# A gate exponential placed earlier in ScalarE's order, and products without readers in TensorE's closing stage

**Profiler page.** One profiled execution on the slowest core, in us unless ns is written; L12 is line 12 of the kernel. 1 busy time (PEld: TensorE's weight loads), 2 busy tenths in 40 slices (PEclk: granted clock), 3 DMA queues, 4 the chain that ended last, 5 costly groups with the idle time before them and its releaser, 6 DMA issues. The chain is left out here.

```text
span 1470.6 us, 23646 instructions
## 1 busy us (share of the span) xinstructions
PE 1384.9 (94%) x7384; PEld 907.5 (62%) x7384; DVE 1075.6 (73%) x1739; ACT 977.2 (66%) x2068; POOL 787.7 (54%) x643
## 2 busy tenths in 40 slices
PE   6799999999999997996999999899998999999995
PEld 2578777877778773543555545555556855556663
DVE  4576666677667677586999988799896666565555
ACT  6777777776777762498998949799891334544442
POOL 5578787877787873202998940498894100000001
PEclk9899999999999999997999999999999999999997
DMA  7111011101011102001000000300001200000000
GB/s 275 35 36 36 29 36 36 36 29 35 30 36 36 36 8 71 2 0 64 1 1 1 1 0 1 132 0 1 1 1 38 86 1 1 1 1 1 1 0 29
DMA packets 19629, 42.75 MB, mean 29 GB/s; under 512 B 4604, under 2 KB 7876, under 8 KB 18788
## 3 DMA queue, kind: packets, MB, share of 16 engines
q1 hardware_dynamic: 19556, 41.83, 8.5%
HBM read 40.58 MB, written 1.05 MB: 28 GB/s over the span
## 5 line engine op out<-in xcount | busy, mean ns | idle before, releaser
L851 POOL TENSOR_TENSOR m2h_G<-m2h_G,m_cb 128x768 f32<-128x768 f32 x128 | 233.6, 1825 | 76.9 <-ACT m2h_G L893 76.8
L1053 DVE SCALAR_TENSOR_TENSOR m2h_conv<-m2h_ps_x,m_vec,m2h_conv 128x506 f32<-128x506 f32 (+2 forms) x192 | 143.1, 745 | 113.1 <-ACT m2h_conv L903 104.8
L893 ACT ACTIVATE m2h_G<-m2h_ps_diff,m_minus_cum_tok 128x256 f32<-128x256 f32 (+1 forms) x512 | 173.8, 423 | 31.1 <-PE m2h_ps_diff L969 30.6
L1694 POOL TENSOR_TENSOR fmr_state<-fmr_state,fmr_c_row 128x512 f32<-128x512 f32 x128 | 159.6, 1275 | 25.2 <-DVE fmr_state L1755 25.2
L1694 POOL TENSOR_TENSOR bmr_state<-bmr_state,bmr_c_row 128x512 f32<-128x512 f32 x128 | 159.7, 1277 | 24.5 <-DVE bmr_state L1755 24.5
L2364 POOL TENSOR_SCALAR rah_var_eps<-rah_mean_var 128x2 f32<-128x2 f32 x8 | 1.8, 230 | 278.3 <-DVE rah_mean_var L2678 278.3
L1814 PE MATMUL bmr_ps_y<-bmr_state,ident 128*128 128x512 f32 x256 | 127.6, 598 | 0.2
L1814 PE MATMUL fmr_ps_y<-fmr_state,ident 128*128 128x512 f32 x256 | 126.5, 594 | 0.2
L936 PE MATMUL m2h_ps_out<-m_wo,m2h_hidden 128*128 (+1 forms) x512 | 121.0, 379 | 0.1
L1755 DVE TENSOR_TENSOR_SCAN fmr_state<-fmr_decay,fmr_ps_inp 128x512 f32<-128x512 f32 x96 | 110.2, 1200 | 11.8 <-PE fmr_ps_inp L1802 8.7
L1755 DVE TENSOR_TENSOR_SCAN bmr_state<-bmr_decay,bmr_ps_inp 128x512 f32<-128x512 f32 x96 | 110.3, 1200 | 10.2 <-PE bmr_ps_inp L1802 6.2
(11 more groups left out here) (400 smaller groups left out, 3532.1 us busy)
## 6 DMA issues: line engine op xcount, KB each, us to landing
m_w<-in_m_w SPq DMA_DIRECT2D x64, 256.0 KB, 2.5
raw_w<-in_ra_w SPq DMA_DIRECT2D x8, 768.0 KB, 5.6
m_wo<-in_m_wo SPq DMA_DIRECT2D x1, 4096.0 KB, 16.9
m2s_factors<-in_L_ffn_factors SPq DMA_DIRECT2D x1, 2048.0 KB, 7.8
raw_w_r<-in_ra_w_r SPq DMA_DIRECT2D x8, 176.0 KB, 3.3
x_feat<-in_x_feat SPq DMA_DIRECT2D x1, 1024.0 KB, 5.1
x_tok<-in_x_tok SPq DMA_DIRECT2D x1, 1024.0 KB, 20.7
bm_w_xz<-in_fm_w_xz SPq DMA_DIRECT2D x1, 1024.0 KB, 5.6
```

Of the source, the lines that this page charges most:

```text
L851: pool.tensor_tensor(G[:, q, b, :, :], G[:, q, b, :, :], chip.m2_cb[:, 2 * half + b, :].unsqueeze(1).to_broadcast([P, 2, M2_BLOCKS]), ALU. ...
L893: e = act.activation(G[:, q, b, h, lo:hi], ps_diff[:, n % 2, lo:hi], ACT.Exp, bias=chip.m2_minus_cum_tok[:, 4 * half + 2 * b + j, h, bass. ...
L1053: m = dve.scalar_tensor_tensor(out=out, in0=ps_x[:, :].rearrange("p (b t) -> p b t", b=2)[:, :, 0:SEQ - back], scalar=chip.m2_vec[:, bass. ...
L1694: pool.tensor_tensor(state[:, j, :], state[:, j, :], c_row[:, S % 2, :], ALU.mult).then_inc(read_ready, 1)
```

**Timings so far.**

- median of three runs: 1471.35 us (1469.23 to 1472.22)
- the profiled execution, its time and its span: 1472.43 us, 1470.6 us
- TensorE busy over the span: 1384.9 us (94%)
- VectorE, ScalarE, GpSimd busy: 1075.6, 977.2, 787.7 us
- mean granted TensorE clock: 0.976
- TensorE busy in 1440 to 1445, 1445 to 1450, 1450 to 1455, 1455 to 1460 us: 3.68, 3.93, 1.88, 1.45 of 5 us

**Computes.**

```python
x = _layernorm(x + _L1_xattn_ref(x, ctx_512, ...), axis=-1)
...
score = cont.sum(axis=-1)
gate = jax.nn.sigmoid(imp_slope[None, :, None] * (score - imp_center[None, :, None]))
sel_scale = gate.max(axis=1)[..., None]
sel_idx = gate.argmax(axis=1)
...
mod_x_bias = ETA * (bias + degen_up)
return (1.0 - sel_scale) * x + sel_scale * mod_x_bias
...
x = _layernorm(x + _L1_ffn_ref(x, ...), axis=-1)
```

**Patch.** The exponential of the first half's gate goes from behind the attention's last copies to a place inside the last step but one. In TensorE's list 28 products of a 128x128 weight with 512 columns are added in three groups, of 4, 16 and 8. They write the bank ps_q[0], which nobody reads before it is written anew. The wait for the additions of the attention output (out_read, 8) moves up ahead of the first group, and a wait for the second half's scores is put ahead of the third.

```diff
--- before.py
+++ after.py
@@ -2418,6 +2418,11 @@
                                 m = pe.matmul(bank[:, h, 0:EX_WIDE], x_feat[:, k, t * P:(t + 1) * P], weights[:, k, :],
                                               start=(k == 0), stop=(k == KD - 1))
                             m.then_inc(proj_made, 1)
+
+                    def keep_busy(count):
+
+                        for _ in range(count):
+                            pe.matmul(ps_q[0][:, :], M_parts[0][:, 0, 0, 0:P], x_parts[0][:, 0, 0:512], start=True, stop=True)
 
                     def turn_picked(half, bank):
                         pe.wait_ge(pick_ready, half + 1)
@@ -2575,13 +2580,17 @@
                     turn_picked(0, flat(ps_s[0][:, :, :]))
                     expert_out(0, ps_s[1])
                     expert_out(1, ps_s[0])
+                    pe.wait_ge(out_read, 8)
+                    keep_busy(4)
                     pe.wait_ge(t_kept, 4 * STEPS)
                     turn_x(2, flat(ps_t[:, :, :]))
                     pe.wait_ge(c_kept, STEPS)
                     turn_x(3, ps_c[:, :])
-                    pe.wait_ge(out_read, 8)
                     expert_project(2, in_two(ps_z[:, :]))
                     expert_project(3, ps_o)
+                    keep_busy(16)
+                    pe.wait_ge(scored_ex, 2)
+                    keep_busy(8)
                     turn_picked(1, ps_q[0])
                     expert_out(2, in_two(ps_q[1][:, :]))
                     expert_out(3, ps_t)
@@ -2651,9 +2660,10 @@
                             act.activation(zq[:, :], ps_z[:, :], ACT.Copy).then_inc(zq_kept, 1)
                         if p == STEPS - 1:
                             write_feat(1, ps_o[:, :, :])
+                        if p == STEPS:
+                            gate_exps(0)
                         if back:
                             keep_turned(p - 1, 1, 0)
-                    gate_exps(0)
                     keep_picked(0, ps_s[0][:, :, :].rearrange("p a b -> p (a b)"))
                     shrink_x(0)
                     write_feat(2, ps_t[:, :, :])
```

**Forecast.** The closing stage was taken as one chain of waits alternating between VectorE, TensorE and ScalarE. Gains of 1.1, 0.4 to 2.2, 0.4 and about 1 us sum to 2.9 to 4.7; 3.3 taken, giving 1468.0 us, range 1465.6 to 1470.4.

**After the run.** New time over old: 0.9975, so close to no change.

The changed kernel takes 1468.86 us (median of 22 runs, 1466.05 to 1472.34) where the kernel before takes 1472.23 us beside it (22 runs). The ratio is 0.9975 with a 95% interval of 0.9967 to 0.9983, that is 3.7 us less (2.5 to 4.9 us: one minus the ratio, times 1472.23). The profiled execution took 1469.36 us with a span of 1467.6 us.

What follows compares the result with a forecast made beforehand.

Steps and rivals of the forecast that it cites:

- The order of the first gate: Closing stage: with the exponential earlier, VectorE chooses experts in its 6.56 us idle time and additions end about 1.2 us earlier; 1.1 us.
- Transposition and projection of the second half at full clock: TensorE from 1445 on: full instead of half clock saves 0.4 to 2.2 us, part hidden by VectorE's statistics and copies.
- The last transposition: TensorE after the 5.99 us pause: the transposition, 1.07 us before, gains 0.4 us.
- the first output product: End of the closing stage: the first product of the expert output gains about 1 us.
- the clock may recover only after the projection has begun: TensorE's clock in the closing stage: possible late recovery, given as reason to take 3.3 us from 2.9 to 4.7 us.
- The strongest way to the slower side: Clock stays half, added products take some 0.48 us each, 24 end at about 1462; kernel 1475 us; slower by over 0.2%: 0.07.

**Why the prediction came true in the main, and which of its sizes were off.**

The kernel got 3.4 us faster by the medians (1472.23 to 1468.86) and 3.7 us by the ratio of 0.9975 (0.9967 to 0.9983). I had forecast 1468.0 us, 3.3 us less than the 1471.35 us known then. That the forecast lies so near is partly luck: the whole kernel's saving is known to about 1.2 us either way, the 1471.35 us came from three runs, and one deduction in the sum was not needed. The main cause is TensorE's clock: the added products, which nobody reads, keep it at full speed through the closing stage. That stage, from ScalarE's last copy of the attention's context to the last scaling of the output norm, shrank from 27.98 to 24.10 us in the profiled executions. With the products alone and the exponential at its old place it took 25.19 us; with the exponential moved and no products, 26.17 us. The whole kernels with one part alone cannot be told apart (2.1 us less, 0.7 to 3.4, and 2.2 us less, 0.7 to 3.5), so this ranking is read from one trace of each.

- **The order of the first gate: right, and in size.** I had said that VectorE's choice of experts for the first half of the tokens would fall into the 6.56 us in which it waited for ScalarE's exponential, and that the additions of the attention output would end 1.2 us earlier, worth 1.1 us. Beside the start of the stage the last addition ended 1.19 us earlier, and putting the exponential back cost 25.19 - 24.10 = 1.09 us.
- **Transposition and projection of the second half at full clock: right in direction, with a wide term.** I gave 0.4 to 2.2 us, since VectorE's statistics would hide part. A projection fell from 2.03 to 1.09 us, and the second half's scores began 2.45 us earlier in the stage, 1.36 us of it beyond the order's 1.09. TensorE saved over 1.8 us on the two projections alone; the rest was hidden behind VectorE and GpSimd, as the changed kernel's chain of waits shows.
- **The last transposition (0.4 us) and the first output product (1 us): right.** The transposition fell from 1.07 to 0.63 us. The product fell from 2.08 to 1.13 us, and VectorE's addition after it came 0.94 us earlier still; there it waits for ScalarE now.
- **The step that missed: "the clock may recover only after the projection has begun".** The four gains of the sum (the order, transposition and projection, the last transposition, the first output product) came to 2.9 to 4.7 us, and for a late recovery I took 3.3 us, near the low end. In the changed kernel's trace the clock did not fall at all until TensorE's last work was done: 1.00 in every stretch from 1440 to 1460 us. Measured, the four come to 1.09 + 1.36 + 0.44 + 0.94 = 3.83 us of the 3.88 us measured in the stage.
- **The strongest way to the slower side did not occur.** It needed the clock to stay at half while 24 products ran. Even with the first four products taken out, where the clock did fall near 1445 us, it was back for the second projection, and 24 products took 5.85 us, inside the pause. That stage took 24.76 us. What the products would take if the clock were still at half when they begin, no run shows.

What each group holds, in the stage: with the exponential moved it took 26.17 us without products, 25.57 us with the first four, 24.76 us with the last 24 and 24.10 us with all 28. So the first four, which bridge the pause ahead of the transposition of x, were worth 0.60 or 0.66 us, and the last 24, which bridge the long pause while VectorE scores and picks, 1.41 or 1.47 us. These two add up. The order and the products do not: the order was worth 1.81 us without products and 1.09 us with them. In the kernel without products the moved exponential went with full clock for the second projection too (1.09 us for 2.02), which the products give in any case.

TensorE's granted clock was at 0.50 or 1.00 in these traces: 0.50 behind the pauses, and 1.00 throughout where all the products filled them. The Trainium skill says on its page "TensorE: Matmul & The Clock Gate", section "What's actually happening": "the default state is throttled, and activity releases the throttle". The traces agree: the stretch from 1445 to 1450 us had 0.53 in the kernel before and 1.00 with the products, and one projection took 2.03 and 1.09 us. The price of the added products was 3.89 us for 16 and 5.85 us for 24, or 0.24 us each, as the prediction had it; from start to start it is (3.89 - 0.39) / 15 = 0.23 us, with 0.39 us for one product by itself. In the same page's section "Back-to-back issue gap" the spacing of an isolated product at full clock is its columns / 2.4 plus 2.5 ns, by which an estimate for 512 columns is 0.216 us; for a stream of weight loads and products, which this is, the section has about 0.131 us. Measured, 0.23 us is near the first (8% above it) and far above the second.

One thing stays open. With the exponential moved and only the first four products the profiled stage saved 2.41 us, but the whole kernel only 1.0 us (-0.1 to 2.4). The profiled execution was the fastest of its twelve (1465.99 us, median 1470.71) and had the highest mean granted clock (0.982 against 0.978 to 0.981), so its stage may be better than that of the others.

**What to carry to other kernels.**

In a stage where TensorE works in short pieces between waits, read the granted clock beside the pauses: a matrix product that takes twice its earlier time marks work that pays for the pause before it. Products without readers, into a bank that is free, keep the full clock through such pauses, provided that they end before the next real operand is ready; here 28 of them were worth 2.07 us of a 26.17 us stage. Before that, look whether one engine's order holds back another: one exponential of 0.22 us stood so late in ScalarE's list that VectorE idled for 6.56 us, and moving it was worth 1.09 us beside the products.

**What was not expected of the hardware.**

The fall of the clock needed no long pause. In the kernel before, TensorE's pauses from 1440 us to the fall were of 0.47 and 0.68 us, with work between them, and the fall came inside the next one, of 1.23 us. The clock also rose and fell with a delay, seen in the stretches of one microsecond of the kernel before:

```profile
1444.00:1445.00 1.00, 0.83 (x4) 0.38 (x2) 1.00 (x5) 0.38 (x1) 0.91 (x2) 1.00 0.00 0
1445.00:1446.00 1.00, 0.00 (x0) 0.00 (x0) 0.91 (x3) 0.00 (x0) 0.85 (x3) 0.64 0.00 0
...
1451.00:1452.00 1.00, 0.88 (x4) 0.56 (x3) 0.47 (x3) 0.00 (x0) 0.00 (x0) 0.50 0.00 0
1452.00:1453.00 1.00, 0.00 (x0) 0.00 (x0) 0.97 (x5) 0.00 (x0) 0.00 (x0) 0.95 0.57 196
...
1455.00:1456.00 1.00, 0.00 (x0) 0.00 (x0) 0.97 (x5) 0.23 (x1) 0.00 (x0) 0.76 0.00 0
```

Full clock came back at about 1452, just when the projections were over, and was spent on an idle engine; it had fallen again between 1455 and 1456, before the transposition at 1457.87. The same stretches with the exponential moved and no products:

```profile
1445.00:1446.00 1.00, 0.86 (x4) 0.62 (x4) 0.73 (x3) 0.00 (x0) 0.62 (x3) 0.63 0.00 0
...
1448.00:1449.00 1.00, 1.00 (x8) 1.00 (x8) 0.53 (x3) 0.00 (x0) 0.92 (x2) 0.67 0.00 0
```

The clock fell in the same microsecond (0.63 for 0.64), but the transposition of x began at 1445.14 instead of 1446.05, and the clock rose again between 1448 and 1449 us, in time for the second projection: 1.09 us for 2.02. With the exponential moved and the last 24 products alone it rose in the same microsecond, again before any product. So two traces have the earlier rise with the earlier transposition, and one has neither. That the shift of 0.91 us caused it is likely but not shown, as no other execution was traced.
